# The first SAGE layer's two products made inside the edge-sorting loop

### Which function is being tuned?

```python
def _sage_layer(h, src, dst, W_self, W_neigh, b):
    msgs = jnp.take(h, src, axis=0)
    agg = jax.ops.segment_sum(msgs, dst, num_segments=N_NODES)
    deg = jax.ops.segment_sum(jnp.ones((src.shape[0],), h.dtype), dst, num_segments=N_NODES)
    h_neigh = agg / jnp.maximum(deg, 1.0)[:, None]
    return h @ W_self + h_neigh @ W_neigh + b
...
h = jnp.maximum(_layernorm(x, axis=-1), 0.0)
x1 = jax.nn.relu(_sage_layer(h, src, dst, W_self0, W_neigh0, b0))
x1 = _sage_layer(x1, src, dst, W_self1, W_neigh1, b1)
```

### What does the change do?

After the norm of a group, the sort loop transposes the normalised rows of two groups earlier on TensorE, copies them out of PSUM on ScalarE, and multiplies them by both weight matrices into two PSUM banks. The bank of the own product is seeded with the bias by a ScalarE copy. A group later ScalarE copies both products out, and two stores replace the one of the normalised rows. The first sum pass gathers rows of the neighbour product, seeds each PSUM group with the own product times the degree, and ends with ReLU, writing the layer's output. The first call of `sage_pass` is gone. A `Sqrt` ahead of ScalarE's loop is new. In `fold_layers` only the semaphores are fewer.

```diff
             @block.scalar  (order_edges)
-                with act.Fori(0, GROUPS // 2) as it:
...
+                def copy_turned(g, half):
+                    act.wait_ge(h_turned, g + 1)
+                    act.copy(hb_t[:, half], bank(k, 4)).then_inc(h_turn_copied, 1)
+
+                def seed_bias():
+                    act.copy(bank(k, 6), k.b["b0"][:, :, :]).then_inc(bias_seeded, 1)
+
+                def take_parts(g, half, stored):
+                    act.wait_ge(parts_done, g + 1)
+                    act.wait_ge(parts_stored[half], stored)
+                    for n in range(2):
+                        ins_ = act.copy(parts_out[:, half, n], bank(k, 5 + n))
+                    ins_.then_inc(parts_made, 1)
+
+                def group(g, half, lap, behind=3):
+
+                    for b in range(DEPTH):
+                        if b == 1 and behind > 1:
+                            copy_turned(g - 2, half)
+                        if b == 2 and behind > 1:
+                            if behind > 2:
+                                take_parts(g - 3, 1 - half, (lap - 2 + half) * 32)
+                            act.wait_ge(parts_made, g - 2)
+                            seed_bias()
+                        weigh(g, b)
+                    normalise(g, half)
+
+                act.activation(warm[:, :], k.eps[:, :], ACT.Sqrt)
+                act.wait_ge(own_opened, 1)
+                for g in range(4):
+                    group(g, g % 2, g // 2, g)
+                with act.Fori(2, GROUPS // 2) as it:
                     for half in range(2):
...
+                        group(it * 2 + half, half, it)
...
             @block.tensor  (order_edges)
+                def turn_nodes(g, half):
+                    pe.wait_ge(h_made, g + 1)
+                    if not isinstance(g, int) or g:
+                        pe.wait_ge(h_turn_copied, g)
+                    for n in range(GT):
+                        mm = pe.transpose(bank(k, 4)[:, n, :], hb[:, half, n, :], k.ident[:, :])
+                    mm.then_inc(h_turned, 1)
+
+                def multiply_nodes(g, half):
+                    pe.wait_ge(h_turn_copied, g + 1)
+                    pe.wait_ge(bias_seeded, g + 1)
+                    for n in range(GT):
+                        for p in range(2):
+                            mm = pe.matmul(bank(k, 5 + p)[:, n, :], hb_t[:, half, n, :], k.w_first[:, p, :],
+                                           start=p == 0, stop=True, skip_group_check=True)
+                    mm.then_inc(parts_done, 1)
+
+                def tiles_of(g, half, first):
                     for b in range(DEPTH):
-                        tile(it * DEPTH + b, b, False)
+                        tile(g * DEPTH + b, b, first and half == 0)
+                        if b == 0 and not first:
+                            turn_nodes(g - 2, half)
+                        if b == 2 and not first:
+                            multiply_nodes(g - 2, half)
...
             @block.sync  (order_edges)
-                    sp.wait_ge(h_made, g + 1)
+                    sp.wait_ge(parts_made, g + 1)
                     sp.sem_inc(k.sp_pass, 1)
-                    sp.dma_start(rows(normed, g * GT, GT), hb[:, half]).then_inc(h_stored[half], 16)
+                    for n, to in enumerate((neighbour, own)):
+                        sp.dma_start(rows(to, g * GT, GT), parts_out[:, half, n]).then_inc(parts_stored[half], 16)
...
             graph_pass
+                for q in range(GT):
+                    ins = act.activation(k.ps[:, first + q, 0:D], seed[:, r, q, :], ACT.Copy,
+                                         scale=own_scale[:, bass.ds((lap * UNROLL + n) * GT + q, 1)])
+                ins.then_inc(seeded.sem, 1)
...
-                    ins = act.activation(block_of(sums, r)[:, q, :], k.ps[:, (n % 2) * GT + q, 0:D], ACT.Copy,
+                    ins = act.activation(block_of(sums, r)[:, q, :], k.ps[:, (n % 2) * GT + q, 0:D],
+                                         ACT.Copy if own_scale is None else ACT.Relu,
                                          scale=out_scale[:, bass.ds((lap * UNROLL + n) * GT + q, 1)])
...
             build
-            lambda: prepare(k, ins, t0),
-            lambda: graph_pass(k, t0, k.agg, k.mean_scale, own=False),
-            lambda: sage_pass(k, t0, w["self0"], w["neigh0"], b["b0"], t1),
+            lambda: prepare(k, ins, t0, r0),
+            lambda: graph_pass(k, t0, t1, k.mean_scale, own_table=r0, own_scale=k.in_degree),
```

More of the change, by code:

```diff
@@ L177, in setup @@
     k.w = {n: sb("w_" + n, [P, P]) for n in
-           ("self0", "neigh0", "self1", "neigh1", "ni", "nj", "ea", "q", "k", "u", "gcn", "g0", "g1", "g2")}
+           ("self1", "neigh1", "ni", "nj", "ea", "q", "k", "u", "gcn", "g0", "g1", "g2")}
+    k.w_first = sb("w_first", [P, 2, P])
     k.wf_diff = sb("wf_diff", [P, P])
@@ L202, in setup @@
     k.mean_scale = sb("mean_scale", [P, TILES])
+    k.in_degree = sb("in_degree", [P, TILES])
     k.dinv_w = sb("dinv_w", [P, TILES])
@@ L235, in constants_and_loads @@
     wf = ins["L1_gnn_Wf"]
-    loads = [(k.w["self0"][:, :], ins["L0_gnn_W_self0"]), (k.w["neigh0"][:, :], ins["L0_gnn_W_neigh0"]),
+    loads = [(k.w_first[:, 0, :], ins["L0_gnn_W_neigh0"]), (k.w_first[:, 1, :], ins["L0_gnn_W_self0"]),
              (k.w["self1"][:, :], ins["L0_gnn_W_self1"]), (k.w["neigh1"][:, :], ins["L0_gnn_W_neigh1"]),
@@ L308, in _, with prepare @@
             dve.tensor_tensor(k.w["nj"][:, :], k.w["nj"][:, :], k.wf_diff[:, :], ALU.subtract)
-def prepare(k, ins, normed):
+def prepare(k, ins, neighbour, own):
     with ExitStack() as ctx:
@@ L315, in prepare, with order_edges @@
                   for o in ("src", "dst")}
-        order_edges(k, ins, starts, normed)
+        order_edges(k, ins, starts, neighbour, own)
         for n, o in enumerate(("dst", "src")):
             plan_steps(k, n, o, starts[o])
-def order_edges(k, ins, starts, normed):
+def order_edges(k, ins, starts, neighbour, own):
     nc, s = k.nc, k.s
@@ L362, in order_edges @@
         root, rstd, shift = (sb(n, [P, 2, GT]) for n in ("x_root", "x_rstd", "x_shift"))
-        x_landed, h_stored = ([sem(f"{name}{n}") for n in range(2)] for name in ("x_landed", "h_stored"))
+        hb_t = sb("h_first_t", [P, 2, GT, P])
+        parts_out = sb("first_parts", [P, 2, 2, GT, D])
+        warm = sb("root_warm", [P, 1])
+        x_landed, parts_stored = ([sem(f"{name}{n}") for n in range(2)] for name in ("x_landed", "parts_stored"))
         stats_ready, mv_ready, x_root_ready, rstd_ready, shift_ready, h_made = (sem(n) for n in (
             "x_stats_ready", "x_mv_ready", "x_root_ready", "x_rstd_ready", "x_shift_ready", "h_made"))
+        own_opened = sem("own_opened")
+        h_turned, h_turn_copied, bias_seeded, parts_done, parts_made = (sem(n) for n in (
+            "h_turned", "h_turn_copied", "bias_seeded", "parts_done", "parts_made"))
         ea_in = ins["edge_attr_70"].rearrange("(p t) c -> p t c", p=P)
@@ L542, in _ @@
                 c.mark(dve.tensor_scalar(k.mean_scale[:, :], deg_ps[0], 1.0, None, ALU.max))
+                dve.tensor_scalar(k.in_degree[:, :], deg_ps[0], 1.0, None, ALU.max)
                 c.mark(dve.tensor_scalar(k.dinv_w[:, :], deg_ps[1], 1.0, None, ALU.add))
@@ L563, in weigh, with normalise @@
                                        scale=ew_part[part][:, bass.ds(t, 1)]).then_inc(weighted_ready.sem, 1)
-                with act.Fori(0, GROUPS // 2) as it:
-                    for half in range(2):
[L567 to L578, removed]
+                def normalise(g, half):
+                    act.wait_ge(mv_ready, g + 1)
+                    act.activation(root[:, half, :], mv[:, half, :, 1], ACT.Sqrt, bias=k.eps[:, 0:1]
+                                   ).then_inc(x_root_ready, 1)
+                    act.wait_ge(shift_ready, g + 1)
+                    for n in range(GT):
+                        ins_ = act.activation(hb[:, half, n, :], xb[:, half, n, :], ACT.Relu,
+                                              bias=shift[:, half, n:n + 1], scale=rstd[:, half, n:n + 1])
+                    ins_.then_inc(h_made, 1)
@@ new lines, in _ @@
+                act.activation(warm[:, :], k.eps[:, :], ACT.Sqrt)
[3 more added lines that the diff above has]
+                with act.Fori(2, GROUPS // 2) as it:
+                    for half in range(2):
+                        group(it * 2 + half, half, it)
+                for g in range(GROUPS - 3, GROUPS):
+                    if g > GROUPS - 3:
+                        copy_turned(g, g % 2)
+                    take_parts(g, g % 2, g // 2 * 32)
+                    if g < GROUPS - 1:
+                        act.wait_ge(parts_made, g + 1)
+                        seed_bias()
@@ L607, in tile @@
                         degrees(t - 1, (b - 1) % DEPTH, first and b == 1)
-                for t in range(DEPTH):
-                    tile(t, t, True)
```

(94 more changed lines are left out.)

### Where does the old version spend its time?

The page is one execution under the profiler, slowest core; times in us unless marked ns, Lnnn a source line. Parts: engine busy times, 40 slices in busy tenths (PEclk is TensorE's granted clock), DMA queues, the critical chain, the costliest instruction groups (busy, mean ns, idle before and its releaser), DMA issues. The chain is left out here.

```text
span 7685.3 us, 147390 instructions
## 1 busy us (share of the span) xinstructions
PE 4949.5 (64%) x26744; PEld 3840.9 (50%) x26745; DVE 4320.5 (56%) x14095; ACT 3504.3 (46%) x9444; POOL 4758.4 (62%) x5143
## 2 busy tenths in 40 slices
PE   4766663557956586888886666567544456566565
PEld 2333222557945575655655555553233455555555
DVE  7888883223422396444455676446788544444444
ACT  2666661333323365222223476335577555455333
POOL 2777772774177623777772113774588777777777
PEclk9888986778977798999998988778655577777777
DMA  1222323335723497555555655556555445455566
GB/s 46 79 77 78 81 74 104 95 101 195 255 87 101 137 367 277 163 163 166 164 163 167 202 190 181 151 160 227 187 171 172 138 147 151 134 155 149 170 205 190
DMA packets 659013, 1195.23 MB, mean 156 GB/s; under 512 B 181233, under 2 KB 197172, under 8 KB 658886
## 3 DMA queue, kind: packets, MB, share of 16 engines
q1 hardware_dynamic: 465830, 751.31, 30.1%
q0 software_dynamic: 188448, 427.79, 19.1%
q10 hardware_dynamic: 4608, 14.92, 0.7%
HBM read 740.93 MB, written 453.18 MB: 155 GB/s over the span
## 5 line engine op out<-in xcount | busy, mean ns | idle before, releaser
L1148 POOL DMA_INDIRECT ring<-table,staged x2352 | 2372.1, 1009 | 715.1 <-issue 619.1
L1226 PE MATMUL ps<-ring,hot 128*128 x9408 | 1842.0, 371 | 1292.8 <-DVE hot L1189 1084.3
L1226 PEld LDWEIGHTS ps<-ring,hot 128*128 128x128 f32 x9408 | 1671.6, 273 | 1463.6 <-issue 1461.1
L1189 DVE TENSOR_TENSOR hot<-iota,rel_dst 128x512 f32<-128x512 f32 x980 | 661.7, 690 | 1638.5 <-POOLq L1128 1306.0
L1652 POOL DMA_DIRECT2D table<-out x294 | 159.1, 541 | 726.3 <-ACT out L1737 267.9
L1253 ACT ACTIVATE sums<-ps,mean_scale 128x128 f32<-128x128 f32 x784 | 224.1, 368 | 714.2 <-PE ps L1226 714.0
L660 POOL DMA_INDIRECT rec_src<-staged_src,place x392 | 378.5, 965 | 232.5 <-issue 129.5
L600 PE MATMUL ps<-onehot_tile,from_on 128*128 128x392 bf16 x782 | 301.7, 386 | 300.8 <-DVE pos L499 299.4
L499 DVE CUSTOM_DVE_ANT_0 products<-onehot_tile,ps 128x392 bf16<-128x392 bf16 x784 | 402.8, 548 | 159.4 <-DMA rec_dst<-staged_dst,place 157.0
L2226 POOL DMA_INDIRECT nj<-table,staged_ij x392 | 384.8, 982 | 119.5 <-issue 117.7
L660 POOL DMA_INDIRECT rec_dst<-staged_dst,place x392 | 378.3, 965 | 119.4 <-issue 119.4
(11 more groups left out here) (403 smaller groups left out, 11286.0 us busy)
## 6 DMA issues: line engine op xcount, KB each, us to landing
seed<-table SPq DMA_DIRECT2D x392, 256.0 KB
table<-out POOLq DMA_DIRECT2D x294, 256.0 KB
agg<-sums SPq DMA_DIRECT2D x196, 256.0 KB, 2.1
h<-table SPq DMA_DIRECT2D x196, 256.0 KB
agg<-agg SPq DMA_DIRECT2D x196, 256.0 KB
addend<-residual SPq DMA_DIRECT2D x196, 256.0 KB
x<-residual SPq DMA_DIRECT2D x196, 256.0 KB
table<-total SPq DMA_DIRECT2D x196, 256.0 KB, 2.1
```

What stands on the lines that cost most here:

```text
L1148: pool.indirect_dma_start(ring[:, q * D:(q + 1) * D], None, table, bass.IndirectOffsetOnAxis(ap=staged[:, b, q:q + 1], axis=0)).then_inc(k ...
L1189: ins = dve.tensor_tensor(hot[:, q:q + HALF, :], k.iota[:, :].unsqueeze(1).to_broadcast([P, HALF, P]), k.rel[o][:, bass.ds(step + q, HALF) ...
L1226: pe.matmul(flat[:, bass.ds(banks[q], D)], hot[:, region * REGION + q, :], ring[:, bass.ds(slots[q], D)], start=False, stop=True, skip_gro ...
```

### How long did it take before?

| what | value |
|---|---|
| time, median of three (7671.39 to 7674.57) | 7673.46 us |
| the profiled execution's own time; its span | 7686.89 us; 7685.3 us |
| TensorE / VectorE / ScalarE / GpSimd busy, whole span | 64% / 56% / 46% / 62% |
| sort loop, a slice of 48 us from 1008 us: TensorE / VectorE / ScalarE / GpSimd busy | 34.00 / 39.87 / 30.71 / 34.75 us |
| first sum pass, 48 us from 1488 us, same order | 27.77 / 11.64 / 16.34 / 37.17 us |
| first node pass, 48 us from 1920 us, same order | 46.66 / 23.50 / 18.75 / 9.20 us |
| node pass, ScalarE copy of 128x512 from PSUM | 585 ns each |

### What happened to the run time?

The kernel now needs 1.4% more time.

The kernel became slower by 1.4%: 7778.51 us (four runs, 7772.95 to 7784.0) against 7672.43 us before (four runs), a ratio of 1.0136 with a 95% interval of 1.0123 to 1.0148. The profiled execution after has a span of 7777.0 us.

A forecast was written before the change was run, and what follows sets the result against it. The sort loop was taken as bound by GpSimd's eight scatters per group, the first sum pass by GpSimd's gathers. From 7673 us, 293 saved and 5, 40 and 10 added gave 7435 us, between 7390 and 7500.

The forecast's parts named there:

- The node pass that goes away: Between first and next sum pass: deleting the first node pass removes about 293 us of 305, all on the path.
- The first sum pass: First sum pass: stays bound by GpSimd's gathers; seed and three ScalarE activations per group cost 0 to 10 us, taken 5.
- The sort loop: Sort loop, paced by GpSimd's scatters: new work costs 0.4 us for each of 98 groups, 40 us, plus 10 us.
- with ScalarE's four added copies and the doubled store I take 0.4 us: Sort loop: part-paid TensorE excess, ScalarE's four added copies and the doubled store together cost 0.4 us per group, 40 us.
- the longer pipeline: Around the sort loop: filling and emptying the longer pipeline costs 10 us.
- The products in front of the rank product: Sort loop: eight products at 193 ns hold TensorE 1.5 us; VectorE feels about 1.3 us, over the 0.8 us slack.
- The slower way that was named: Sort loop: TensorE and ScalarE put all new work into VectorE's chain, over 3.1 us per group, about 7700 us; chance 0.02.

### Why was the prediction wrong?

The main cause of the slower time is an order of DMA issues. In the changed kernel SyncE issues the stores of a group's products only behind its wait for the norm of four groups later, and ScalarE may not copy out new products before the store of the ones two groups older has landed, since there are two buffers. That store so came once per group into the chain from norm to norm, and the sort loop grew by 406.0 us, from 10.5 to 14.7 us a group. With nothing changed but the place of the stores in SyncE's program, so that they go out when the products are ready (early stores), the kernel took 7405.38 us in place of 7778.51, and its sort loop 1066.0 us in place of 1428.0, so 362 of the 406 us went away. With the stores moved only in front of the wait for the norm, but behind SyncE's wait for a landed scatter, the kernel took 7486.93 us, and ScalarE still waited for a store in 34 of 68 groups: either wait in front of the stores can hold the buffer.

- The node pass that goes away was put at 293 us, all of it on the path. It measured 292.0 us: 308.6 us from the last gather of the first sum pass to the next pass's first gather shrank to 16.6.
- The first sum pass was to cost 5 us more, between 0 and 10, for its seeds. It took 515.1 us against 522.0, so 6.9 us less: GpSimd's gathers set the pace, and the seeds hide behind them. The 392 gathers kept GpSimd busy for 395.6 us in place of 402.8, with the same 119.2 us idle between them; why they were shorter is open.
- The sort loop was to cost 50 us: 40 for 98 groups at 0.4 us, and 10 for a longer pipeline. It cost 406. The step that failed is the sentence "with ScalarE's four added copies and the doubled store I take 0.4 us": the new instructions were priced by their durations, and what each waits for was not followed. ScalarE's copy of the products waits for a store, that store stands in SyncE's order behind the norm of the group just before, and the norm stands, through VectorE's program, behind the ranks that TensorE makes after the products. From the whole diff, with SyncE's program in it, this closes into a ring. The 10 us for the longer pipeline did not show outside the loop: the stretches in front of it and behind it changed by 1.4 and 0.2 us, both shorter.
- The products in front of the rank product were put at 1.5 us of TensorE's time, eight weight loads of 193 ns. The count was wrong: in the traces each float32 product is two weight loads (784 for the 392 products of one matrix in the node pass before, sixteen for the eight here), and with early stores they kept the weight loads busy for 1.89 us a group. That their price came out about right is therefore partly luck: with early stores VectorE waits 1.1 us a group for the rank product, where 1.3 was forecast, and the loop takes 44.0 us more than before the change (1066.0 against 1022.0), where 50 us were. The products were not the main cause. With early stores and six of the eight products left out the loop takes 1020.5 us, and the kernel is 43 us faster (7362.39 against 7405.38).
- The slower way that was named, all new work of TensorE and ScalarE in VectorE's chain at over 3.1 us a group, gave the right engines and about the right time (7700 us for 7779 measured), but a chance of 0.02, and it left out the link that closed the chain, the store. With the late stores kept and six of the eight products left out, the kernel still took 7558.98 us, and ScalarE still waited 2.5 us a group for the store.

In the trace of the kernel after, the sign was plain. In one turn of the loop the two stores went out 0.93 and 1.38 us after the norm ended, although their data had been ready for 24.7 us. The Trainium skill, "DMA: Bandwidth & Descriptors", section "Anatomy of one DMA — SWDGE (gpsimd) path", says that a DMA engine never waits on a semaphore: any such wait is done by the sequencer that issues the DMA, before it sends it. The traces fit this for SyncE's stores: SyncE stood 4.2 us a group at its wait for the norm (225.7 us in 54 waits), and moving the stores ahead of that wait and the one for the attributes was enough to have them early. The Trainium skill, "Perfetto Trace Analysis", section "Optimization Strategy", says that the same gap coming back on the engine that should be saturated can mean too little room for the next tile, for example too few buffers. Here such a gap came back in every group on GpSimd, which had set the pace before: 5.0 us a group (400.9 us in 81 waits). It fell to 1.1 us (74.2 us in 68 waits) with the same two buffers once they were emptied in time; more buffers were not tried.

### What carries over to other kernels?

Price new work in a loop twice: by the engine time it adds, and by the waits it adds, followed round until they come back to where they began. Here the first price alone gave 50 us, and the loop took 406 us more. A buffer's store belongs in the issuing engine's program where its data become ready; behind a wait for a later stage it makes that stage a condition for freeing the buffer, and with two buffers a loop that was pipelined turns into one chain. When several engines each wait once per group, in a circle, look for the wait that ends on a DMA, and ask what the DMA's issuer was waiting for.

### What did the runs show of the hardware?

TensorE's granted clock was lower in the kernel that waits: 0.86 between 300 and 1100 us with the late stores of the change, 0.98 with early ones. These are windows of the kernel after, with the late stores (us, busy us by engine, then TensorE's granted clock, DMA share, GB/s): the two idle stretches in front of the products, and the products of two groups in a row, eight of them as sixteen instructions each time.

```profile
904.50:907.60 3.10, 0.00 (x0) 0.00 (x0) 1.23 (x7) 1.75 (x4) 2.19 (x4) 1.00 0.19 67
907.60:909.50 1.90, 1.84 (x16) 1.87 (x17) 0.00 (x0) 1.90 (x7) 1.59 (x2) 1.00 0.04 2
917.70:921.00 3.30, 0.00 (x0) 0.01 (x1) 1.30 (x7) 1.78 (x4) 2.41 (x3) 0.80 0.30 103
921.00:924.40 3.40, 3.37 (x16) 3.40 (x17) 0.00 (x0) 1.86 (x7) 1.91 (x2) 0.50 0.03 2
```

The first group had the full clock of 2.4 GHz; in the second it fell to 0.50, the level of 1.2 GHz, after an idle stretch of about the same length, and the products took 3.4 us instead of 1.9. Their weight loads took 1.86 us in only 6 of 53 groups between 300 and 1100 us, and up to 3.49 us in the others. In the run that moved the stores only in front of the norm wait, where TensorE waited 1.2 us a group for the seed (82.1 us in 67 waits) in place of 3.2 (171.6 in 53), they took 1.86 us in 63 of 68. So the products ran slower where TensorE had waited longer for them; what made the clock fall in one group and not in the next these rows do not show. The median of one weight load of the products was 333 ns with late stores and 192 ns with early ones. Per group the loads took 3.08 us (163.2 over 53) and 1.89 us (138.2 over 73), between 300 and 1100 us. That difference of 1.19 us and ScalarE's 2.48 us add up to 3.67 us, close to the 3.73 us by which a group became shorter. The sum is an estimate, since the two were not separated by a run of their own.

The two stores of 256 KB each took 3.0 and 3.3 us in the median from issue to landing with the late stores (54 of each, 300 to 1100 us); in one turn 3.50 us passed from the issue of the second (902.32 us) to the start of the copy that waited for it (905.82 us). And ScalarE's two table loads in each pass through the sort loop, which is two groups (86 of 1283 ns in 86 groups between 200 and 1100 us before) are gone after the change. It puts a `Sqrt` ahead of the loop; whether that alone removes them was not tested. 1.28 us a group of ScalarE's time came free, which covers about half of the four added copies (2.33 us by their means of 561, 589, 589 and 589 ns).
